# The order of scores and transposes in an attention block, and of ScalarE's copies and exponentials

**Profiler page.** How to read it: one execution, slowest core, us unless ns; L and a number is a source line. 1 busy time by engine, 2 the same in 40 slices (tenths; PEclk the granted TensorE clock), 3 DMA queues, 4 the chain that set the end, 5 groups by cost and what they waited for, 6 DMA issues and landing times.

```text
span 1219.4 us, 35942 instructions
## 1 busy us (share of the span) xinstructions
PE 1197.5 (98%) x14352; PEld 884.8 (73%) x14352; DVE 936.8 (77%) x1910; ACT 885.8 (73%) x1885; POOL 673.7 (55%) x814
## 2 busy tenths in 40 slices
PE   6899999999999999999999999999999999999999
PEld 3677777777777777777777777777776777777888
DVE  8877777777777777777787787888877787777863
ACT  4777777777777777777778776777778777777432
POOL 1666555555556655565555554555655555644653
PEclk9999999999999999999999999999999999999999
DMA  5221211122222211211222211122222112130313
GB/s 153 53 53 47 52 45 45 28 54 54 53 53 53 54 45 45 54 28 45 54 53 54 53 44 25 39 54 55 53 53 53 47 45 51 28 99 28 122 62 105
DMA packets 39174, 66.84 MB, mean 55 GB/s; under 512 B 8097, under 2 KB 18657, under 8 KB 39009
## 3 DMA queue, kind: packets, MB, share of 16 engines
q1 hardware_dynamic: 34768, 62.45, 20.5%
q10 hardware_dynamic: 4240, 2.10, 0.6%
HBM read 13.54 MB, written 2.23 MB: 13 GB/s over the span
## 4 chain that ended last, share of the span: by engine, by line
PE 94%; DVE 3%; ACT 1%; issue 1%; POOL 1%; DMA 0%; ACTq 0%; DVEq 0%
PE s_ps L1045 31%; PE o_ps L1086 20%; PE turned L1061 14%; PE m_ps L1010 10%; PE m_ps L1001 10%; PE o_ps L1250 1%; PE s_ps L1223 1%; PE m_ps L1250 1%; PE s_ps L1225 1%; PE s_ps L1224 1%; DVE neg_max L749 1%; ACT probs L509 1%; PE m_ps L1100 0%; DVE heads L709 0%; PE s_ps L993 0%
## 5 line engine op out<-in xcount | busy, mean ns | idle before, releaser
L749 DVE TENSOR_REDUCE neg_max<-s_ps 128x1 f32<-128x1024 f32 x512 | 621.6, 1214 | 230.6 <-PE s_ps L1045 230.4
L425 POOL TENSOR_SCALAR probs<-probs,rden 128x128 f32<-128x128 f32 (+7 forms) x512 | 376.5, 748 | 467.3 <-DVE rden L766 467.3
L518 ACT COPY probsT<-turned 128x128 f32<-128x128 f32 (+7 forms) x512 | 325.5, 636 | 197.7 <-PE turned L1061 196.7
L509 ACT ACTIVATE probs<-s_ps,neg_max 128x1024 f32<-128x1024 f32 (+7 forms) x512 | 380.7, 744 | 49.2 <-DVE s_ps L755 27.7
L1086 PE MATMUL o_ps<-probsT,v 128*64 128x128 f32 (+1 forms) x3456 | 294.8, 309 | 0.4 <-ACT heads L532 0.4
L1061 PEld LDWEIGHTS turned<-ident,probs 64*128 64x128 f32 x4608 | 203.0, 138 | 107.8 <-issue 70.1
L1086 PEld LDWEIGHTS o_ps<-probsT,v 128*64 128x64 f32 x3456 | 212.8, 137 | 94.0 <-issue 70.9
L1061 PE MATMUL turned<-ident,probs 64*128 64x64 f32 x4608 | 239.2, 228 | 2.3 <-POOL probs L425 2.3
L1045 PE MATMUL s_ps<-k_high,q_high 64*128 64x512 f32 x512 | 231.8, 453 | 3.4 <-ACT probs L509 3.0
L1045 PE MATMUL s_ps<-k_high_swap,q_high_swap 64*128 64x512 f32 x512 | 232.2, 453 | 2.6 <-ACT probs L509 2.4
L1045 PE MATMUL s_ps<-k_low_swap,q_high_swap 64*128 64x512 f32 x512 | 200.9, 392 | 0.0
(11 more groups left out here) (176 smaller groups left out, 1395.7 us busy)
## 6 DMA issues: line engine op xcount, KB each, us to landing
q_high_swap<-q_high SPq DMA_DIRECT2D x62, 256.0 KB, 3.5
q_low_swap<-q_low SPq DMA_DIRECT2D x62, 256.0 KB, 4.6
k_high_swap<-k_high SPq DMA_DIRECT2D x62, 128.0 KB, 2.2
k_low_swap<-k_low SPq DMA_DIRECT2D x62, 128.0 KB, 2.4
expert_w<-weight_rows SPq DMA_DIRECT2D x32, 128.0 KB, 3.0
probsT<-weight_rows SPq DMA_DIRECT2D x32, 128.0 KB, 3.0
out<-wqk ACTq DMA_DIRECT2D x7, 256.0 KB, 2.3
stream<-in_L_attn_x SPq DMA_DIRECT2D x3, 512.0 KB, 5.6
```

Of the source, the lines that this page charges most:

```text
L425: nc.gpsimd.tensor_scalar(pr[:, 0:(t + 1) * P], pr[:, 0:(t + 1) * P], rden[:, s % STEPS:s % STEPS + 1], 1.0, ALU.mult, ALU.mult).then_inc( ...
L509: nc.scalar.activation(probs[s % P_SLOTS][:, 0:(t + 1) * P], s_ps[k][:, 0:(t + 1) * P], ACT.Exp, bias=neg_max[:, s % STEPS:s % STEPS + 1], ...
L518: nc.scalar.copy(probsT[group % 2][:, row:row + t + 1, block % 2, :].rearrange("p j (r q) -> p r j q", r=2), turned[:, :, 0:(t + 1) * DH]. ...
L749: nc.vector.tensor_reduce(neg_max[:, s % STEPS:s % STEPS + 1], s_ps[k][:], AX.X, ALU.max, negate=True)\
```

**Old kernel.**

- median of 3 runs: 1219.83 us (1218.97 to 1222.01)
- the profiled execution, its own time: 1221.0 us
- its span in the profile: 1219.4 us
- TensorE (PE) busy: 1197.5 us, 98%
- its weight loads (PEld) busy: 884.8 us, 73%
- VectorE (DVE) busy: 936.8 us, 77%
- ScalarE (ACT) busy: 885.8 us, 73%
- GpSimd (POOL) busy: 673.7 us, 55%
- chain that ended last: PE 94%, DVE 3%, ACT 1%
- row maximum, L749, mean of 512: 1214 ns
- mask, L755, mean of 512: 299 ns
- exponential, L509, mean of 512, and its sum's read: 744 ns, 197 ns
- copy of transposes, L518, mean of 512: 636 ns
- mean granted TensorE clock: 0.997

**Computes.**

```python
x = L0_attn_x                                    # (4, 1024, 128)
x = x + attention(layernorm(x), Wq, Wkv, Wo, bo)
x = x + routed_ffn(layernorm(x), ...)

def attention(x, Wq, Wkv, Wo, bo):               # HEADS = 16, DIM_HEAD = 64
    q, k, v = heads of x @ Wq, x @ Wkv
    s = einsum('bhid,bhjd->bhij', q * 64 ** -0.5, k)
    gm = max(s, axis=-1)                         # over all columns, masked ones too
    p = where(causal_mask, 0.0, exp(s - gm))
    num = einsum('bhij,bhjd->bhid', p, v)
    out = num / (sum(p, axis=-1) + 1e-8)
    return heads_joined(out) @ Wo + bo
```

**Change tried.** TensorE's program of a block becomes: first scores, short transposes, second scores, long transposes, unit, products. ScalarE now takes the short transposes of block - 2 at the head of a block (until now it took those of block - 1 behind the second exponential, ahead of the unit), and its first exponential stands in front of the copy of the long transposes. One copy is added behind the loop for the short transposes of the last block but one, whose place was in the loop.

```diff
@@ ScalarE
             for n in range(PAIRS):
                 for e in range(BLOCKS):
                     block = n * BLOCKS + e
+                    if block >= 2:
+                        take_T(block - 2, FIRST_T)
                     if (n, e) in EXTRAS:
                         take_extra(n, e)
+                    exps(block, 0)
                     if block >= 2:
                         take_T(block - 2, SECOND_T)
-                    exps(block, 0)
                     if block == PAIRS * BLOCKS - 1:
                         take_heads(n, 0)
                     exps(block, 1)
-                    if block >= 1:
-                        take_T(block - 1, FIRST_T)
                     take_unit(n, e)
...
             end = PAIRS * BLOCKS
+            take_T(end - 2, FIRST_T)
             take_T(end - 2, SECOND_T)
             take_T(end - 1, FIRST_T)
@@ TensorE
                     block = n * BLOCKS + e
+                    scores_of(block, 0)
                     if block >= 2:
                         transposes(block - 2, FIRST_T)
-                    scores_of(block, 0)
                     if block == 0:
                         fill_v_first(0, first_bank["v", 0])
                     scores_of(block, 1)
```

**Effect.** Run time went up by 4.0%.

The changed kernel took 1269.41 us (median of 4 runs, 1267.02 to 1269.99), the kernel before 1220.05 us beside it: a ratio of 1.0399, 95% interval 1.0386 to 1.0411, so 4% slower. The profiled execution took 1269.83 us, with a span of 1268.3 us and the same granted clock of 0.997.

What follows compares the result with a forecast made beforehand. The prediction took TensorE, busy for 98% of the span, to bound the kernel. New waits less what moved transposes fill gave about +1.1 us per eight blocks, 32 times, +35 us; it predicted 1253 us, range 1220 to 1278.

Steps and rivals of the forecast that it cites:

- its own terms: Whole kernel: new waits less what moved transposes fill, about +1.1 us per eight blocks, 32 times, +35 us.
- TensorE has no spare time: Where the change acts, TensorE is busy for 98% of the span, so each new wait lengthens the kernel.
- this wait would be almost 1 us: Long transposes in one of eight blocks: they need the short copy, which would end near 618.5, not 617.37.
- waits of 0.1 to 0.5 us in most other blocks: New TensorE waits expected in most blocks, besides the large one in one of eight.
- what the wait was put down to: ScalarE's queue: the short copy comes only after the unit's and heads' copies (0.5 us each), delaying the long transposes.
- the long copy between the exponentials: ScalarE: the copy (0.9 to 1.0 us) moves the second exponential's end from 616.65 to 617.0; second scores still wait.
- The gain that was offered: Short transposes (0.1 to 0.3 us) move into the second scores' waits for exponentials, taking back at most some 30 us.

**Why the forecast held, and which of its steps did not.**

**The cause of the outcome.** Short and long transposes share the same two banks, the buffer into which TensorE writes them, so the long ones may start only when ScalarE has copied the short ones out. Before, both scores of a block (1.5 us of TensorE) lay in between and covered that round trip. The change leaves only the second scores (0.8 us). The copy of 0.27 to 0.6 us, with its way there and back, does not fit, and TensorE, which has no slack, stands still. In front of the long transposes the weight loads were held 94.2 us in 226 waits, where it had been 1.2 us in 6. It was shown by length: with TensorE in the new order and ScalarE's short copy directly behind the second exponential, halving that copy took the time from 1255.6 to 1229.9 us, while the same halving in the old order changed nothing (1221.3 us both). No run gave the short and the long transposes banks of their own.

**Where the time went.** The traces give the start of every TensorE matmul. Added up over the attention, from one start to the next (us):

| | before | changed | changed, short copy put back | the same, copy halved |
|---|---|---|---|---|
| from the last scores to the long transposes behind them | 56 | 98 | 79 | 58 |
| within the long transposes | 87 | 98 | 98 | 91 |
| within the scores | 282 | 299 | 299 | 300 |
| short transposes, and all other steps in front of them and of scores | 185 | 160 | 163 | 166 |

So in the changed kernel the wait for the short copy cost 42 us in front of the long transposes, and 11 us within them, where the first weights are now loaded 0.03 us ahead of the matmuls and not 0.23 us. The other two rows are +17 and -25 us. Together they give 45 of the 49 us. Units and products took the same in these four kernels, within 1 us.

**The direction and the size.** The forecast was slower, 1253 us with a range of 1220 to 1278, that is 33 us more (its own terms, 35 us on 1219.8, give 1255); measured were 49 us more, 1269.4 us. It read rightly that TensorE has no spare time, that the long transposes would wait for the short copy, and that in the block behind the heads' copy this wait would be almost 1 us (0.93 us in the mean of 32 such blocks). Its waits of 0.1 to 0.5 us in most other blocks were measured too (0.16 to 0.48 us in six of eight), but partly by luck: it put them down to another cause, as the next step tells.

**The step that failed: what the wait was put down to.** The forecast blamed ScalarE's order, the short copy queued behind the unit's and heads' copies. That queue is worth 14 us: with the short copy put back ahead of them the kernel still took 1255.6 us, the waits in the other blocks were almost those of the changed kernel, and ScalarE stood idle before 249 of its 256 short copies. TensorE's new order with ScalarE's old one took 1275.3 us, more than the whole change. What the forecast left out is the round trip itself. Its two terms stood in the trace of the kernel before:

```profile
615.82 0.46 PE L1061 MATMUL turned<-ident,probs 64*128 64x64 f32 x8
...
616.10 0.47 PE L1045 MATMUL s_ps<-k_high,q_high 64*128 64x512 f32 x1
...
616.65 0.58 ACT L518 COPY probsT<-turned 128x512 f32<-128x512 f32 x1
```

The short transposes of 4 tiles take 0.46 us and their copy 0.58 us. The two hand-overs between the engines add 0.09 and 0.11 us (measured in the changed kernel), 1.24 us in all. With only the second scores behind them there are 0.28 us until those start and the 0.8 us that they take, 1.08 us. This doesn't fit, whatever ScalarE's order.

**The step that had the wrong sign: the long copy between the exponentials.** The forecast counted the second exponential's delay as a cost, 617.0 instead of 616.65 in its block, and had the second scores still wait for it. In the changed kernel the second scores of that block showed no wait, and over the span their waits for exponentials fell from 34.0 us in 120 to 6.7 us in 36. With TensorE in the new order, the first exponential ahead of the long copy took 20 us off (1275.3 to 1255.6 us), since the first scores open the next block and need it sooner.

**The gain that was offered.** The forecast allowed up to 30 us for transposes moved into the waits of the second scores for exponentials. The last row of the table shows 25 us, but they were not lying in those waits: before the change the step from the first scores to the second was 0.245 us in the mean, against 0.23 us without a wait, so the 34.0 us of held loads cost some 4 us. About 10 us of the gain are in the short transposes themselves (34 us before, 24 us after): their weight loads now run under the scores in front of them.

**A term that the sum left out.** The first matmuls of the scores now all start behind work of another kind, where half of them followed other scores before: their mean rose from 453 to 488 ns. The table's third row has it as 17 us. It came with TensorE's new order in every kernel that had it (485 to 490 ns), and no run isolated its cause. It takes back most of the gain above, so that without the wait for the copy the change would have come out about even, by an estimate: 8.5 us of loss were left with the halved copy, and some 5 us of them are what was left of that wait.

**What belongs together.** ScalarE's new order under TensorE's old one took 1353.2 us: the short transposes at the head of a block then wait for the long copy of the block before, behind the first exponential, and the scores wait behind them. Moving the first scores to the head of the block removes that wait and opens the smaller one between the transposes.

**What to carry to other kernels.**

Where two steps of an engine share a buffer that another engine empties, count the work that lies between them on the first engine against the whole round trip (finish, copy, release), and do it before asking how busy the other engine is. Putting work into one wait takes it from the cover of another, and here the cover was worth more than the wait. A held weight load is not yet lost time: compare the starts of the matmuls. To find out whether a copy is on the path, halve it in the new order and in the old one.

**What the runs showed of the hardware.**

A weight load can be late at almost no cost as long as the matmul before it still streams. The load of the long transposes comes at the start of the last score matmuls when nothing holds it; held until 0.21 us behind that start (the kernel with the halved copy), it let the transposes follow 0.02 us late, while held until 0.44 us behind (the changed kernel, second block shown), it put them 0.24 us late. So a view of held loads says more than was lost: of 94.2 us in front of the long transposes 42 us were lost between the matmuls, and of 34.0 us in front of the second scores of the kernel before some 4 us.

TensorE is split by rows for scores and transposes (64*128 in the rows) and by columns for units and products (128*64). Where the split changed, the next weight load came only about at the end of the matmuls in flight: it was held 0.07 us behind transposes, 0.17 or 0.39 us behind products, 0.37 us behind scores, and 0.81 us behind units of 512 columns. Part of that is the streaming of the matmuls in front: behind the same units a product, which keeps the split, was held 0.29 us. From start to start of the matmuls the price of a change is smaller: 0.52 us from the unit to a transpose against 0.42 us to a product, and 0.32 us from the scores to a unit against 0.23 us to a transpose. The Trainium skill says on its page "TensorEngine Tiling (Array Packing)", section "Tiling Modes", that changing the tiling mode, and not just the tile, drains TensorE. These traces agree, with about 0.1 us of TensorE's time for each of these two kinds of change.

Putting the unit between scores and transposes doubled the number of such changes, from two to four in a block, and the kernel went from 1269.4 to 1292.9 us, although the wait for the copy was gone (19.0 us of TensorE's waits for it fell to 0.4 us).
